# The product x2 Ws computed in the scores stage instead of the heads stage of a four-layer graph network

### What does this kernel compute?

```
# end of layer 2: batch norm of y, then residual and layer norm
x2 = _layernorm(x1 + _batchnorm(y, norm2_g, norm2_b))
# layer 3, for each head h
Wx = x2 @ Ws[h] + Wb[h]
s = Wx[v_tgt] @ a_w[h, :d] + Wx[v_src] @ a_w[h, d:] + a_b[h]
s = leaky_relu(s, 0.2)
alpha = segment_softmax(s, v_tgt)
out_h = segment_sum(alpha[:, None] * Wx[v_src], v_tgt)
```

### What was edited?

In the heads stage the Ws product, its evacuation, the store of wx and the split of x2 into halves go; uv is now four plain fp32 matmuls of 16 columns a tile, from one unsplit copy. The scores stage loads x2 back, transposes and splits it again, multiplies and stores wx. For the first 44 tiles VectorE makes the low halves and evacuates with the bias. For the other 35 GpSimd makes the low halves, behind its last gather, ScalarE evacuates, and the bias comes in as one more matmul. Gathers go into one large buffer, with their indices read in place, and all scores are computed at once behind the last of them. The softmax's steps on TensorE and ScalarE are interleaved with the late tiles. The weights of the heads are kept to the end of the program.

```diff
 def head_products(...):
-                    nc.vector.tensor_tensor(out[s % 2][:, :], p_out[s % 2][:, :], bias[:, :], ALU.add).then_inc(out_made, 1)
...
-                over_tiles(dve, NT, 4, (1, norm_sums), (0, scale_y), (2, norm_scale), (5, evacuate), (3, rest))
+                over_tiles(dve, NT, 4, (1, norm_sums), (0, scale_y), (2, norm_scale), (4, evacuate_uv))
...
-                    multiply_halves(nc, p_out[s % 2][:, :], xT, s % 2, range(KC), w_halves, range(KC))
-                    for n, half in enumerate((xT.lo[s % 2], xT.hi[s % 2])):
-                        for k in range(KC):
-                            ins = nc.tensor.matmul(p_uv[s % 2][:, 0:4 * HEADS], half[:, k, :], wa_both[:, k, :],
-                                                   start=n == 0 and k == 0, stop=n == 1 and k == KC - 1)
+                    for k in range(KC):
+                        ins = nc.tensor.matmul(p_uv[s % 2][:, 0:2 * HEADS], xf[s % 2][:, k, :], wa[:, k, :],
+                                               start=k == 0, stop=k == KC - 1)
...
 def edge_softmax(...):
+        BY_DVE = 44
...
+            @block.sync
+            def _(sp):
+                for w, W in turned_weights:
+                    w.load(sp, W)
+                for n in range(len(tiles) + 3):
+                    if n < len(tiles):
+                        wait(sp, x_turned, n - 3)
+                        sp.dma_start(xt[n % 4][:, :], rows(x2, tiles[n])).then_inc(x_in[n % 4], 16)
+                    if n >= 3:
+                        wait_out(sp, n - 3)
+                        sp.dma_start(rows(wx, tiles[n - 3]), out[(n - 3) % 4][:, :]).then_inc(out_stored[(n - 3) % 4], 16)
...
             @block.tensor
             def _(pe):
+                for w, _ in turned_weights:
+                    w.turn(pe)
+                softmax = softmax_on_pe(pe)
+                next(softmax)
+                for n in range(len(tiles) + 1):
+                    if n < len(tiles):
+                        pe.wait_ge(x_in[n % 4], 16 * (n // 4 + 1))
+                        wait_rest(pe, n - 2)
+                        wait(pe, xf_made, n - 1 - BY_DVE)
+                        turn_blocks(nc, c, p_turn[n % 2], xt[n % 4]).then_inc(x_turned, 1)
+                    if n > 0:
+                        m = n - 1
+                        wait_rest(pe, m)
+                        wait_out(pe, m - 2)
+                        if m >= BY_DVE:
+                            nc.tensor.matmul(p_out[m % 2][:, :], pick[:, :], bias_rows[:, :], start=True, stop=False)
+                        add_halves(nc, p_out[m % 2][:, :], xT, m % 2, w_halves, m < BY_DVE).then_inc(product, 1)
+                        if m > BY_DVE:
+                            next(softmax, None)
...
             @block.scalar
             def _(act):
+                for n in range(len(tiles) + 2):
+                    if n < len(tiles):
+                        act.wait_ge(x_turned, n + 1)
+                        wait(act, product, n - 1)
+                        copy_blocks(nc, xT.hi[n % 2][:, :, :], p_turn[n % 2]).then_inc(xT.hi_made, 1)
+                        if n >= BY_DVE:
+                            wait_rest(act, n - 2)
+                            nc.scalar.copy(xf[n % 2][:, :, :], p_turn[n % 2][:, :].rearrange("p (k m) -> p k m", k=KC))\
+                                .then_inc(xf_made, 1)
+                    if n - 2 >= BY_DVE:
+                        m = n - 2
+                        act.wait_ge(product, m + 1)
+                        wait(act, out_stored[m % 4], 16 * (m // 4))
+                        nc.scalar.copy(out[m % 4][:, :], p_out[m % 2][:, :]).then_inc(late_out, 1)
+                    if n > BY_DVE + 5:
+                        next(softmax, None)
...
+            @block.gpsimd
+            def _(pool):
+                for t in range(NET):
+                    for n, lst in enumerate(("src_list", "dst_list")):
+                        nc.gpsimd.indirect_dma_start(out=part[n][:, t, :], in_=uv[:, :], out_offset=None,
+                                                     in_offset=bass.IndirectOffsetOnAxis(ap=c[lst][:, t:t + 1], axis=0))\
+                            .then_inc(gathered[n], 16)
+                pool.wait_ge(xT.made, BY_DVE)
+                for n in range(BY_DVE, len(tiles)):
+                    pool.wait_ge(xf_made, n - BY_DVE + 1)
+                    pool.wait_ge(product, n - 1)
+                    nc.gpsimd.tensor_tensor(xT.lo[n % 2][:, :, :], xf[n % 2][:, :, :], xT.hi[n % 2][:, :, :],
+                                            ALU.subtract).then_inc(late_rest, 1)
...
             @block.vector
             def _(dve):
+                for n in range(BY_DVE + 1):
+                    if n < BY_DVE:
+                        dve.wait_ge(xT.hi_made, n + 1)
+                        wait(dve, product, n - 1)
+                        rest_of_blocks(nc, xT.lo[n % 2][:, :, :], p_turn[n % 2], xT.hi[n % 2][:, :, :])\
+                            .then_inc(xT.made, 1)
+                    if n > 0:
+                        m = n - 1
+                        dve.wait_ge(product, m + 1)
+                        wait(dve, out_stored[m % 4], 16 * (m // 4))
+                        V.tensor_tensor(out[m % 4][:, :], p_out[m % 2][:, :], bias[:, :], ALU.add).then_inc(out_made, 1)
+
+                for n in range(2):
+                    dve.wait_ge(gathered[n], 16 * NET)
+                then(V.tensor_tensor(raw[:, :, :], part[0][:, :, 0:HEADS], part[1][:, :, HEADS:], ALU.add))
+                then(V.scalar_tensor_tensor(scores[:, 0:NET, :], raw[:, :, :], 0.2, raw[:, :, :], ALU.mult, ALU.max))
```

More of the change, by code:

```diff
@@ L242, in multiply_halves, with add_halves @@
         ins = nc.tensor.matmul(out, x_half[:, i, :], w_half[:, j, :], start=n == 0, stop=n == len(products) - 1)
+    return ins
+def add_halves(nc, out, x, s, w, start):
+    products = [(x.lo[s], w.hi[0], k) for k in range(KC)]
+    products += [(x.hi[s], half, k) for k in range(KC) for half in (w.lo[0], w.hi[0])]
+    for n, (x_half, w_half, k) in enumerate(products):
+        ins = nc.tensor.matmul(out, x_half[:, k, :], w_half[:, k, :], start=start and n == 0, stop=n == len(products) - 1)
     return ins
@@ L1289, in use @@
         self.part = st.slots(st.sb, "part", 2, [P, D])
-        self.ab, self.wa = st.sb("ab", [P, HEADS]), st.sb("wa", [P, KC, 2 * HEADS])
-        self.part_made, self.reduced, self.wa_hi_made = (st.sem(n) for n in ("part_made", "reduced", "wa_hi_made"))
+        self.ab = st.sb("ab", [P, HEADS])
+        self.part_made, self.reduced = st.sem("part_made"), st.sem("reduced")
     def load(self, sp, Ws, Wb, a_w, a_b):
@@ L1318, in reduce @@
     def reduce(self, dve):
-        nc, (bias_uv, wa, wa_both) = self.nc, (self.bias_uv, self.wa, self.wa_both)
+        nc, bias_uv = self.nc, self.bias_uv
         dve.wait_ge(self.halves.landed, 16 * (2 * HEADS + 4))
@@ L1832, in _, with head_products @@
                 over_tiles(pe, NT, 4, (3, turn), (4, multiply), (7, turn_y))
-def head_products(nc, c, x1, y, g2, b2, stats2, head_weights, x2, wx, uv):
+def head_products(nc, c, x1, y, g2, b2, stats2, head_weights, x2, uv):
     with Stage(nc, "heads") as st:
-        w_halves, bias, bias_uv, wa_both = (head_weights.halves, head_weights.bias, head_weights.bias_uv,
-                                            head_weights.wa_both)
+        bias_uv, wa = head_weights.bias_uv, head_weights.wa
         gb, mom = st.sb("gb", [P, 2, KC]), st.sb("mom", [P, KC, 2])
@@ L1845, in head_products @@
         xt, yt = st.slots(st.sb, "xt", 4, [P, D]), st.slots(st.sb, "yt", 4, [P, D])
-        res, xT = st.slots(st.sb, "res", 2, [P, D]), Halves(st, "xT", [P, KC, P])
-        uv_step, uv_sum = st.sem("uv_step"), st.slots(st.sb, "uv_sum", 2, [P, 2 * HEADS])
-        out, out_uv = st.slots(st.sb, "out", 2, [P, D]), st.slots(st.sb, "out_uv", 2, [P, 2 * HEADS])
+        res = st.slots(st.sb, "res", 2, [P, D])
+        xf, xf_made = st.slots(st.sb, "xf", 2, [P, KC, P]), st.sem("xf_made")
+        out_uv = st.slots(st.sb, "out_uv", 2, [P, 2 * HEADS])
         p_row = st.slots(st.ps, "p_row", 2)
-        p_turn, p_out, p_uv = st.slots(st.ps, "p_turn", 2), st.slots(st.ps, "p_out", 2), st.slots(st.ps, "p_uv", 2)
+        p_turn, p_uv = st.slots(st.ps, "p_turn", 2), st.slots(st.ps, "p_uv", 2)
         weights, moments, step, prep, spread = (st.sem(n) for n in ("weights", "moments", "step", "prep", "spread"))
         x_in, y_in = st.slots(st.sem, "x_in", 4), st.slots(st.sem, "y_in", 4)
-        stored = [st.slots(st.sem, f"stored{n}_", 2) for n in range(3)]
-        scaled, shifted, summed, turned, product, out_made = (
-            st.sem(n) for n in ("scaled", "shifted", "summed", "turned", "product", "out_made"))
+        x_stored, uv_stored = st.slots(st.sem, "x_stored", 2), st.slots(st.sem, "uv_stored", 2)
+        scaled, shifted, summed, turned, uv_product, uv_made = (
```

(198 more changed lines are left out.)

10 lines of the change are left out of this document (3 added, 7 removed).

### What did one profiled run look like?

The page is one execution under the profiler, slowest core; times in us unless marked ns, Lnnn a source line. Parts: engine busy times, 40 slices in busy tenths (PEclk is TensorE's granted clock), DMA queues, the critical chain, the costliest instruction groups (busy, mean ns, idle before and its releaser), DMA issues. The chain is left out here.

```text
span 3875.8 us, 62219 instructions
## 1 busy us (share of the span) xinstructions
PE 3222.7 (83%) x14977; PEld 2411.6 (62%) x14977; DVE 2615.4 (67%) x6050; ACT 1295.7 (33%) x2956; POOL 2121.7 (55%) x2523
## 2 busy tenths in 40 slices
PE   6999999939999799999677996999500669985998
PEld 4888888826666577777424885788400137751776
DVE  5333333339999599999814997888412768853898
ACT  0111111118999466666442111222100112221232
POOL 1111111166665499998644774766585557755332
PEclk9999999969999899999888998999755889998999
DMA  3333333355554344444386775788300789988898
GB/s 115 118 116 117 114 118 117 113 164 153 162 164 148 122 144 141 141 144 144 134 271 232 217 218 160 238 259 259 110 6 5 275 267 309 310 280 304 281 296 261
DMA packets 391493, 702.12 MB, mean 181 GB/s; under 512 B 100282, under 2 KB 102889, under 8 KB 391274
## 3 DMA queue, kind: packets, MB, share of 16 engines
q1 hardware_dynamic: 325114, 509.29, 40.2%
q0 software_dynamic: 66288, 191.78, 16.5%
HBM read 406.03 MB, written 294.76 MB: 181 GB/s over the span
## 5 line engine op out<-in xcount | busy, mean ns | idle before, releaser
L436 DVE TENSOR_TENSOR sort_res<-sort_p_out,sort_bias 128x512 f32<-128x512 f32 x158 | 109.3, 692 | 390.0 <-PE sort_p_out L242 390.0
L242 PE MATMUL sort_p_out<-sort_w_hi,sort_xT_hi 128*128 128x512 f32 x948 | 370.9, 391 | 0.0
L242 PE MATMUL sort_p_out<-sort_w_lo,sort_xT_hi 128*128 128x512 f32 x948 | 370.8, 391 | 0.0
L539 POOL CAST sort_pos_i<-sort_rank 125x1 int32 (+1 forms) x80 | 17.0, 212 | 570.3 <-DVE sort_rank L425 513.5
L242 PE MATMUL sort_p_out<-sort_w_hi,sort_xT_lo 128*128 128x512 f32 x948 | 271.6, 408 | 0.0
L242 PEld LDWEIGHTS sort_p_out<-sort_w_lo,sort_xT_hi 128*128 128x128 f32 x948 | 178.3, 188 | 40.4
L242 PEld LDWEIGHTS sort_p_out<-sort_w_hi,sort_xT_hi 128*128 128x128 f32 x948 | 177.9, 188 | 39.6
L511 ACT COPY sort_res<-sort_p_out 128x512 f32<-128x512 f32 x79 | 46.4, 587 | 414.9 <-PE sort_p_out L242 414.9
L242 PEld LDWEIGHTS sort_p_out<-sort_w_hi,sort_xT_lo 128*128 128x128 f32 x948 | 166.5, 189 | 26.4
L2073 POOL DMA_INDIRECT scores_part<-uv,scores_idx x158 | 151.0, 956 | 36.8 <-DVE scores_raw L2098 14.5
L918 DVE COPY sums_res<-sums_p_sum 128x512 f32<-128x512 f32 x158 | 107.6, 690 | 92.9 <-DMA sums<-sums_res 68.6
(11 more groups left out here) (451 smaller groups left out, 10572.3 us busy)
## 6 DMA issues: line engine op xcount, KB each, us to landing
sums<-sums_res SPq DMA_DIRECT2D x237, 256.0 KB, 4.7
from_src<-sort_res SPq DMA_DIRECT2D x79, 256.0 KB, 2.0
from_dst<-sort_res SPq DMA_DIRECT2D x79, 256.0 KB, 2.6
from_x<-sort_res SPq DMA_DIRECT2D x79, 256.0 KB, 2.0
sums<-messages_res SPq DMA_DIRECT2D x79, 256.0 KB, 2.0
update_fx<-from_x SPq DMA_DIRECT2D x79, 256.0 KB, 2.6
x<-update_res SPq DMA_DIRECT2D x79, 256.0 KB, 4.2
conv_xt<-x SPq DMA_DIRECT2D x79, 256.0 KB, 3.0
```

The source lines that it names most:

```text
L242: ins = nc.tensor.matmul(out, x_half[:, i, :], w_half[:, j, :], start=n == 0, stop=n == len(products) - 1)
L436: nc.vector.tensor_tensor(res[n][s % 2][:, :], p_out[n][:, :], bias[n][:, :], ALU.add)\
```

### What were the times without the change?

| what | us |
|---|---|
| time, median of 3 runs (3877.43 to 3882.96) | 3877.61 |
| the profiled execution's own time | 3877.47 |
| its span in the profile | 3875.8 |
| busy in the span: TensorE matmuls | 3222.7 (83%) |
| VectorE | 2615.4 (67%) |
| GpSimd | 2121.7 (55%) |
| ScalarE | 1295.7 (33%) |
| first load issued in the heads stage, at | 2399.28 |
| first index copy of the scores stage, at | 2762.40 |
| first work of GpSimd in the stage behind it, at | 3019.50 |

### What was expected?

The prediction took TensorE to set the heads stage's pace before, a VectorE-GpSimd ring after, and gathers then late tiles to bound the scores stage. It summed 3877.6 - 65 + 79 = 3891.6, rounded to 3891 us, range 3865 to 3918.

### Did it help?

The edit cost 1.5% of the run time.

| | median us (lowest to highest) | ratio to the kernel before, 95% interval |
|---|---|---|
| before | 3877.62 (3877.43 to 3882.96) | |
| with the change | 3936.75 (3929.62 to 3939.66) | 1.0147 (1.0134 to 1.0160) |

A forecast was written before the change was run, and what follows sets the result against it.

The forecast's parts named there:

- -65 us in the heads stage: Heads stage: without the Ws product, 79 tiles pass at 3.37 us instead of 4.09, ending about 65 us earlier.
- +79 us in the scores stage: Scores stage: with the Ws product added it takes about 336 us instead of 257, 79 more.
- I expect 3.37 us a tile; the stage then ends about 65 us earlier: Heads stage: once TensorE is relieved, a VectorE-GpSimd handshake sets 3.37 us a tile, saving about 65 us.
- the ring between VectorE and GpSimd: Heads stage: statistics, scaling of y, GpSimd's addition, next tile's statistics; read as 3.36 us while the pipeline filled.
- the 8 us that it added for the filling: Heads stage: part of the 65 us saving, given only as the filling being at that pace already.
- The scores stage up to the last gather: Scores stage: 44 early tiles end near 178 us, then wait; 158 gathers at 1.27 us end at 201.
- With small slips 3.55 us each, so 124 us: Scores stage: 35 late tiles at 2.87 + 0.41 + 0.23 for the bias matmul, 3.55 us each with slips, 124 us.
- a term of its own: Scores stage: 3.5 us for restart and clock, counted apart from the 124 us of late tiles.
- The softmax hides beside the late tiles: Scores stage: the softmax, 38.6 us before, runs beside the late tiles and adds no term of its own.
- The way to a faster time: Both stages: ring 3.15 us, gathers 1.25, late tiles 3.5, ending at 3868 us; faster by over 0.2% had chance 0.19.

### Why was the prediction wrong?

The forecast was 3891 us, slower, from -65 us in the heads stage and +79 us in the scores stage. It came out slower, at 3936.75 us, but over four times as much and above the range that was given (3865 to 3918). The direction and the main costs of the scores stage were foreseen. In the heads stage a second ring of waits, which set the pace, was missing from the forecast; in the scores stage the late tiles were priced too low.

**The main cause of the measured loss.** The product of x2 with Ws leaves a stage that it filled and enters one where it cannot hide. The scores stage grows by 92.3 us (257.1 to 349.3), because its last 35 ("late") tiles can start only when GpSimd has issued all 158 gathers: TensorE, which has ended the first 44 ("early") tiles 172 us into the stage, waits 29.6 us, and then needs 143 us more, where before the gathers were followed only by the softmax's 39 us. With 53 instead of 44 early tiles the wait is gone and the kernel takes 3900.5 us instead of 3936.8. The heads stage repays only 37.9 us, since behind TensorE, which had needed 4.09 us a tile, stood a ring of waits that passes a tile in 3.71 us. With the load of x1 for the next tile issued ahead of the load of y for this one a tile takes 3.36 us and the kernel 3910.2 us. With both edits it takes 3869.1 us, 0.35% less than before (0.23 to 0.47%). So what made it slower was how the work was arranged in both stages: the same move, with these two edits, is a small gain.

**"I expect 3.37 us a tile; the stage then ends about 65 us earlier": this step failed.** The forecast took the ring between VectorE and GpSimd (statistics, scaling of y, addition, statistics of the next tile) to be the slowest once TensorE is relieved. It measured 3.71 us and 38 us. The 3.36 us behind the forecast had been read from the filling of the pipeline, in the trace of before, for tiles whose x1 had been loaded long ahead. In the steady state a further ring closes: a normalised tile frees the buffer for y's load, behind that load stand two stores and the next load of x1, which lands a median 3.5 us after its issue (3.1 in the kernel before), and the shift waits 0.3 us for it. Only with that load taken out of the queue behind y's did the stage show the 3.36 us, and then it took 296.2 us, 67 less than before. The forecast's own sum, 79 x (4.09 - 3.37), is 57 us; the 8 us that it added for the filling were not worked out, but with the ring as assumed the 65 would have held.

The sign was there in the trace of before: in the tile view of `heads_xt` GpSimd's shift waits for the load of x1 in 66 of 79 tiles. It cost nothing while TensorE was full.

```profile
  DMA heads_xt<-x: 32.2, 66
```

The delay is worse than it looks: the late shift lies over VectorE's scaling, which takes 1.25 to 1.3 us instead of 0.91. GpSimd and VectorE do get in each other's way in these rows: near the end of the stage, where no shift is left to run beside it, the scaling takes 0.66 us (at 2710.50). The Trainium skill, GPSIMD Engine Reference, section Key points, says that GpSimd shares its SBUF interfaces with VectorE and contends with VectorE instructions that have two SBUF inputs; the scaling has two, and the trace agrees, with 0.66 us alone and 1.25 beside the shift.

**The scores stage up to the last gather: right.** The early tiles were to end 178 us into the stage and did so at 172 (2723.83 to 2896); the last gather was to end at 201 and ended at 200.7, at 1.27 us each. The wait between them was foreseen.

**"With small slips 3.55 us each, so 124 us", for the late tiles: this step failed too.** They took 142.6 us. About 2 us of that is the first of them at the lower clock, which the forecast had in a term of its own (3.5 us for restart and clock), so 124 stands against 140. A steady late tile takes 3.85 us and not 3.51, because the bias matmul was priced as one more of twelve, at 0.23 us, and costs 0.62: without it a late tile takes 3.23. That is 12 us. Most of the rest is in the tiles that share their time with the softmax: its own matmuls stand between them, 2.6 us in six places, and TensorE waits 3.1 us, for a low half from GpSimd or for a row of the softmax from VectorE.

**The softmax hides beside the late tiles: right.** VectorE's last instruction of it ends at 2985 and the stage at 3073, so its whole chain costs only those 6 us or so in which it holds up TensorE.

**The way to a faster time, a ring that closes in 3.15 us because the shift no longer slows the scaling, did not occur.** The best that was seen here is 3.36, with the scaling still slowed to 0.91 us.

### What carries over to other kernels?

A pace read from the filling of a pipeline holds only if the loads keep up in the steady state. Look for waits on loads in the trace of before, also on an engine that has time to spare (32.2 us here), and follow the next load back through the order in which its engine issues it, stores between included. When work moves beside another chain, look for the engine that serves both; here an engine with a long list of gathers also owned a step of every late tile, and one number, the tile at which the work changes hands, was worth 36 us. A matmul of another shape should be priced by what it does to the distance between its neighbours, not by its column count: here one of 512 columns cost 0.62 us and not 0.23.

### What did the runs show of the hardware?

The bias matmul has a stationary operand of 64 rows between others of 128, and the weight loads around it no longer overlap. The timeline of the weight loads in the changed kernel shows a gap on either side:

```profile
2995.59 0.36 PEld L268 LDWEIGHTS scores_p_turn<-all_ident,scores_xt 128*128 128x128 f32 x3
2996.11 0.18 PEld L2155 LDWEIGHTS scores_p_out<-scores_bias_rows,scores_pick 64*128 64x128 f32 x1 [0.17 <-issue]
2996.54 0.76 PEld L251 LDWEIGHTS scores_p_out<-heads_w_hi,scores_xT_lo 128*128 128x128 f32 x4 [0.25 <-issue]
```

Leaving it out gave 0.62 us a tile back, where a plain matmul of 512 columns takes 0.23. That the height of 64 is the reason was not tried; a bias matmul padded to 128 rows would show it.

TensorE kept its lower clock, 0.50, all through the heads stage, with 70% of its time busy and short idle times in every tile; before the change, without such idle times, it had 0.99 there. TensorE waited for VectorE's normalised tile in nearly every tile all the same, 95 us in all, and with the load of x1 moved forward a tile took 3.36 us instead of 3.71 at the same 0.50, so the lower clock set no pace here.
